# Later weight fetches at two stage ends, and expert transposes one expert ahead instead of two

### Which function is being tuned?

```python
# layer 0
x = layernorm(x + sliding_window_attention(x))        # 16 heads, window 128
x = layernorm(x + quantised_cross_attention(x, ctx))  # rows of q, k, v, probabilities rounded to 8 bits
x = layernorm(x + gelu_ffn(x))                        # 512 -> 2048 -> 512
# layer 1
x = layernorm(x + state_space(x))                     # conv over time, 16 states per channel, scan
x = layernorm(x + linear_attention(x, ctx))
x = layernorm(x + moe(x))                             # shared expert + top 2 of 8 experts, hidden 256
```

### Which lines change?

self_attention issues the next stage's fetch one step later, after its seventh store instead of its sixth. state_space issues its seventh store before the fetch instead of after it. cross_output writes the order of its bias additions differently. experts turns and copies the input one expert ahead of its use instead of two, with the same buffers.

```diff
@@ self_attention, SyncE
-                if isinstance(n, int) and n == B - 2:
+                if isinstance(n, int) and n == B - 1:
                     ahead.fetch(sp)
                     sp.wait_ge(stored, ONE + 32)
                     ahead.fetch_inputs(sp)
@@ cross_output, GpSimd
             add_bias(0)
-            add_bias(1)
             for n in range(B):
+                if n + 1 < B:
+                    add_bias(n + 1)
                 inverse_root(g, ln, n)
-                if n + 2 < B:
-                    add_bias(n + 2)
@@ state_space, SyncE
                     sp.dma_start(flat(held[:, :, :]), flat(xs[s][:, :, :])).then_inc(held_in, 16)
+                if post:
+                    sp.wait_ge(y_done, ONE + n)
+                    sp.dma_start(tokens(x_out, n - 1), y[:, :, :]).then_inc(stored, 16)
                 if static and n == B - 1:
                     wait_filled(sp, q, 0, GATE + 1)
                     ahead.fetch(sp)
+                    sp.wait_ge(stored, ONE + 16)
                     ahead.fetch_inputs(sp)
-                if post:
-                    sp.wait_ge(y_done, ONE + n)
-                    sp.dma_start(tokens(x_out, n - 1), y[:, :, :]).then_inc(stored, 16)
@@ experts, TensorE
                 turn(0)
-                turn(1)
                 for e in range(E):
                     expand(e)
-                    if e + 2 < E:
-                        turn(e + 2)
+                    if e + 1 < E:
+                        turn(e + 1)
                     if e == E - 1 and more:
                         pe.wait_ge(hid_ready, ONE + n * UPS + E)
                         turn_input(n + 1, 1 - s)
@@ experts, ScalarE
                 copy_turned(0)
-                copy_turned(1)
                 for e in range(E):
                     act.wait_ge(up_ps, ONE + n * UPS + e + 2)
                     if e >= 2:
                         act.wait_ge(hid_ready, ONE + n * UPS + e)
                     act.activation(flat(act1[e % 2][:, :, :]), flat(up1[(e + 1) % 2][:, :, :]), ACT.Silu)\
                         .then_inc(act_ready, 1)
-                    if e + 2 < E:
-                        copy_turned(e + 2)
+                    if e + 1 < E:
+                        copy_turned(e + 1)
```

### What did one profiled run look like?

The page is one execution under the profiler, slowest core; times in us unless marked ns, Lnnn a source line. Parts: engine busy times, 40 slices in busy tenths (PEclk is TensorE's granted clock), DMA queues, the critical chain, the costliest instruction groups (busy, mean ns, idle before and its releaser), DMA issues. The chain is left out here.

```text
span 3276.5 us, 51834 instructions
## 1 busy us (share of the span) xinstructions
PE 2911.2 (89%) x19136; PEld 1909.8 (58%) x19136; DVE 2047.5 (62%) x2551; ACT 1527.8 (47%) x2911; POOL 1007.0 (31%) x937
## 2 busy tenths in 40 slices
PE   7999688788888888869999899999985999989998
PEld 5666355434444444436666677777763556657776
DVE  4788544589999999670111099999998223324444
ACT  3444211288999998641221276666662111114443
POOL 0000044346666665430000067656666000000000
PEclk9999799889999999889999999999996999989999
DMA  2010322268888888640003111111113611200000
GB/s 87 27 39 26 106 62 69 56 132 168 157 169 168 169 169 181 154 158 14 26 26 125 46 46 53 52 52 52 46 46 101 100 35 38 65 20 14 26 26 27
DMA packets 497941, 256.57 MB, mean 78 GB/s; under 512 B 412112, under 2 KB 449616, under 8 KB 496208
## 3 DMA queue, kind: packets, MB, share of 16 engines
q1 hardware_dynamic: 487456, 247.66, 29.9%
q0 software_dynamic: 10288, 6.29, 1.3%
HBM read 121.65 MB, written 33.69 MB: 47 GB/s over the span
## 5 line engine op out<-in xcount | busy, mean ns | idle before, releaser
L1063 DVE TENSOR_REDUCE xh_top<-xh_seen 128x1 f32<-128x512 f32 (+1 forms) x768 | 632.1, 863 | 59.3 <-PE xh_seen L965 45.5
L1035 ACT ACTIVATE xh_prob<-xh_sc,xh_bias,xh_scale 128x1024 int16<-128x1024 f32 (+1 forms) x512 | 610.0, 1201 | 77.7 <-PE xh_sc L965 73.9
L1929 POOL TENSOR_TENSOR ss_state<-ss_du,ss_b_all 128x1024 f32<-128x1024 f32 x128 | 376.0, 2944 | 264.7 <-PE ss_turned L1649 188.1
L965 PE MATMUL xh_seen<-xh_kT,xh_qT 96*128 96x512 bf16 x1024 | 358.0, 392 | 78.4 <-DVE xh_top L1063 76.0
L1969 DVE TENSOR_TENSOR_SCAN ss_state<-ss_decay,ss_state 128x1024 f32<-128x1024 f32 x128 | 377.4, 2949 | 34.4 <-ACT ss_decay L1828 34.4
L965 PE MATMUL xh_sc<-xh_kT,xh_qT 96*128 96x512 bf16 x1024 | 314.2, 389 | 1.3 <-ACT xh_prob L1035 1.3
L1089 POOL CAST xh_probT<-xh_pairs 128x2048 int16<-128x2048 uint8 x128 | 241.8, 1889 | 17.2 <-DMA xh_pairs<-xh_prob 8.8
L1656 PE MATMUL ss_bank<-ss_xc,hold_w_conv 128*128 128x256 f32 x1024 | 237.7, 388 | 0.7 <-ACT ss_xc L1840 0.7
L965 PEld LDWEIGHTS xh_seen<-xh_kT,xh_qT 96*128 96x128 bf16 x1024 | 90.2, 98 | 240.4 <-DVE xh_top L1063 216.0
L1828 ACT ACTIVATE ss_decay<-ss_delta,ss_a 128x255 f32<-128x255 f32 x512 | 210.7, 496 | 25.9 <-DVE ss_state L1969 25.5
L1656 PEld LDWEIGHTS ss_bank<-ss_xc,hold_w_conv 128*128 128x128 f32 x1024 | 195.8, 195 | 29.0 <-ACT ss_xc L1840 1.1
(11 more groups left out here) (281 smaller groups left out, 4962.4 us busy)
## 6 DMA issues: line engine op xcount, KB each, us to landing
ss_b_all<-ss_states SPq DMA_DIRECT2D x8, 2048.0 KB, 7.2
xa_kT<-xp_kT SPq DMA_DIRECT2D x8, 768.0 KB, 6.0
xh_qT<-xa_qT SPq DMA_DIRECT2D x48, 128.0 KB, 3.3
xh_kT<-xa_kT SPq DMA_DIRECT2D x48, 128.0 KB, 3.3
sa_x<-in_x SPq DMA_DIRECT2D x8, 512.0 KB, 3.7
sa_y<-in_x SPq DMA_DIRECT2D x8, 512.0 KB, 4.7
x_after_self_attention<-sa_y_out SPq DMA_DIRECT2D x8, 512.0 KB, 3.0
xp_x<-x_after_self_attention SPq DMA_DIRECT2D x8, 512.0 KB, 6.6
```

What stands on the lines that cost most here:

```text
L965: ins = pe.matmul(out[:, c * D:(c + 1) * D], qT[s][:, t * P:(t + 1) * P], kT[s][:, at + c * D:at + (c + 1) * D], start=True, stop=True)
L1035: act.activation(out, scores, ACT.Exp, bias=bias[t % RING][:, :], scale=scale[s][:, t:t + 1], accum_out=total[s][:, half, t:t + 1]).then_i ...
L1063: ins = v.tensor_reduce(top[t % RING][:, k:k + 1], scores[:, 0:n], AX.X, ALU.max)\
L1929: g.tensor_tensor(state[k % RING][:, :, :], du[s][:, :, :], spread(b_all[s][:, k, :], KD), ALU.mult)\
```

### How fast was the old version?

| | before |
|---|---|
| median of 3 runs | 3278.29 us |
| time of the profiled execution | 3278.29 us |
| span of the profile | 3276.5 us |
| mean granted clock of TensorE | 0.947 |
| PE busy | 2911.2 us (89%) |
| DVE busy | 2047.5 us (62%) |
| ACT busy | 1527.8 us (47%) |
| POOL busy | 1007.0 us (31%) |

### Did it help?

| | before | after |
|---|---|---|
| median | 3277.65 us (4 runs) | 3316.51 us (4 runs) |
| lowest to highest | 3276.08 to 3280.80 us | 3316.19 to 3318.32 us |
| span of the profile | 3276.5 us | 3314.3 us |
| mean granted clock of TensorE | 0.947 | 0.946 |
| PE busy | 2911.2 us | 2918.7 us |

A forecast was written before the change was run, and what follows sets the result against it. The prediction took TensorE to bound the experts stage and summed 3278.3 + 20 (experts) + 13.5 (self-attention) + 1 (state space) = 3313 us. It predicted 3312 us, range 3300 to 3323.

The forecast's parts named there:

- the experts term: Experts stage: 22 us of new copy waits, 4 us for second turns, 6 us of VectorE waits gone; net +20 us.
- Bound: Experts: TensorE bounds the stage; each expand at experts 2 to 7 waits 0.46 us more for ScalarE's copy, 22 us.
- The first expert of a tile: Experts: each tile's second turn leaves the wait for the first copy, where it was hidden; 8 x 0.45 = 4 us.
- Self-attention: End of self_attention: the last residual load, behind the moved burst, lands at 412.3; next stage starts later, +13.5 us.
- State space: state_space: residual behind the burst lands near 2543.8, 3 us after its use, mostly hidden by the second-half wait; +1 us.
- Cross output: cross_output: GpSimd's order of bias additions comes out the same as before, so the stage should not move.
- The clock: TensorE: a lower clock after longer idle stretches may add a few us.

### Why the prediction held, and which term was mis-sized

The main cause of the 38.9 us (3277.65 to 3316.51 us) is a wait of TensorE for ScalarE's copy in the experts stage. With the turns one expert ahead, an expand needs the copy of a turn that was made just before it. Turn, then contract take TensorE 1.31 us; the turn's end and a copy of 1.02 us take 1.76 us. The period of an expert rose from 3.06 to 3.53 us. With the turns one expert ahead as the only change the kernel was 25.6 us slower. With that change and half of each copy left out, TensorE's order of work unchanged, the period was 3.10 us and the kernel within 0.4 us of the kernel before; 3.4 us of this comes from shorter first copies of each tile, for which TensorE waits in every version. So the time follows the copy's end: it was waited for, and the place of the turn by itself costs a few us at most. The second cause is a wait of VectorE at the end of self_attention, for a residual load that was issued behind the moved burst of weight and input loads: 14.3 us with that part alone.

The sum of the prediction had 34.5 us in it, 38.9 us were measured, and most of the difference is in the experts term.

- **Bound.** The prediction took TensorE as the bound of the experts stage and laid one expert of the old timeline out anew: 0.46 us of new wait for 6 experts of 8 tiles, 22 us. Measured from period to period: 0.47 us, which is 22.6 us over 48 experts. It held.
- **The first expert of a tile.** The second turn used to be hidden in the wait for the first copy; exposing it was put at 4 us. It held: the one expand that no turn stood before, the last of a tile, came 2.61 us after the expand before it (3014.17 to 3016.78) and now comes 3.52 us after it (2989.45 to 2992.97), 0.47 us of wait and about 0.45 us of turn. Against these 4 us the prediction took off 8 x 0.73 us for a wait on VectorE's third scaled input that goes. This is the term that was mis-sized: only 3 of the 8 tiles had that wait. The group of these transposes in the experts stage before shows 2.2 us of idle time in all, 3 x 0.73:

```profile
L109 PE MATMUL ex_tp<-ex_ident_b,ex_xe 128*128 128x128 bf16 x512 | 37.8, 219 | 2.2 <-DVE ex_xe L2528 2.2
```

One timeline stretch had been read as if every tile looked alike. The three are the tiles whose 32 shared matmuls were short: TensorE was done early there, and in the other tiles VectorE was ready in time. With 2.2 instead of 6 us the term for experts is 24 us instead of 20. The median rose by 25.6 us with this part alone. Between two profiled executions with shared matmuls of like length (425 and 428 ns) the stage took 364.3 us with this part and 340.1 us without it, 24.2 us more.
- **Self-attention.** Predicted was that the later burst pushes the last residual load back, that VectorE adds it at 412.3, and that the stage ends 13.5 us later. The load was issued at 401.98 (forecast about 402.2), VectorE added it at 412.27, and the next stage starts 13.2 us later; this part alone cost 14.3 us, with an interval of 9 to 20 us. With that one load issued ahead of the burst, and the burst as late as in the changed kernel, the cost was 0.6 us.
- **State space.** The prediction had the same mechanism at work here, with the wait hidden by TensorE's second half: +1 us. The load was forecast to be issued at 2533.5 and to land near 2543.8; with the state_space and cross_output parts alone it was issued at 2533.00 and VectorE added it at 2543.78. The times that the prediction names for this, those of its table, give only about 2528 for the issue: they leave out that the last input load of the fetch holds the queue for another 5.35 us, which the trace before shows. These two parts alone cost 0.8 us, which is nothing clear of noise at plus or minus 0.1%, 3.3 us. The first addition sat behind a wait of 15.97 us that the profile puts down to the load, but before the change it sat 12.75 us behind TensorE at the same place, so only 3.3 us of it were new, and most of those ran while TensorE worked on the second half; the second addition came 0.45 us later.
- **Cross output.** It was predicted not to move: the diff rewrites a loop and gives the same order of instructions. GpSimd's additions waited 43.1 us for loads before and after.
- **The clock.** The prediction left a few microseconds for a lower TensorE clock in longer gaps. From the router's first matmul to the end the granted clock was 0.96 before and 0.95 after, and the 32 shared matmuls of a tile rose from a mean of 413 ns to 425 ns, 2.5 us in all. That is not shown to come from the change: in the kernel with only self_attention's fetch moved, whose experts stage is as before, the clock was 0.95 too and they took 428 ns.

The last point, in the groups by line of that kernel (busy us, mean ns):

```profile
L117 PE MATMUL ex_up<-ex_xT,ex_s 128*128 128x256 f32 x256 | 67.0, 428 | 0.0
```

The parts, each timed alone, add up to 25.6 + 14.3 + 0.8 = 40.7 us against 38.9 us together; the intervals of the first two are each plus or minus about 5.6 us, so nothing speaks for an interplay.

The Trainium skill, ScalarE: Activation LUTs, section What ACT_TABLE_LOAD costs, has an activation with immediate scale and bias cost 186 ns and 0.833 ns per element. By that, the estimate for 1024 elements is 1.04 us and for 512 elements 0.61 us; the traces have 1.02 and 0.59 us. So the length of this copy could have been estimated from that page too; how much of it is waited for comes from the timeline alone.

The second cause is a matter of order in a queue: wherever a residual load was issued right behind a burst, it took 10.1 to 10.8 us from issue to landing, against 4.6 us for the last one of self_attention without a burst ahead of it, and it landed after the burst's last load (in the changed kernel at 412.3 against 411.0 us). The Trainium skill, DMA: Bandwidth & Descriptors, section Queues, rings and completion order, says that each DMA engine consumes the descriptors of a ring in order, though writes may complete out of order; the landings agree with the first half in so far as the load issued last landed last, and no run here shows the second.

### What carries over to other kernels?

The depth of a software pipeline is worth the time between producing a tile and needing it: lay out one period, count from the producer's start, and compare the consumer's earliest start with the end of the copy. Here a copy that ended at 3005.41 was first used at 3008.06 with two experts ahead, 2.65 us to spare; with one ahead the use waited about 0.46 us for it, in a stage whose timeline had shown no idle time there. When a bulk prefetch moves in a queue, look for the small loads issued behind it, and for the first use of each; put the small load ahead of the burst. Before multiplying a wait seen in one iteration by the number of iterations, compare it with its group's total in the view by line.

### What was not expected of the hardware?

The same 32 shared f32 matmuls of a tile, in the same program and place, took either about 7.6 or about 9.3 us from tile to tile. With ScalarE's wait for them as the measure, these are two tiles of the kernel before, after a table load of 1.28 us each:

```profile
2990.72 0.60 ACT L2480 ACTIVATE ex_shared<-ex_up 128x512 f32<-128x512 f32 x1 [6.30 <-PE ex_up L117]
...
3196.26 0.60 ACT L2480 ACTIVATE ex_shared<-ex_up 128x512 f32<-128x512 f32 x1 [7.99 <-PE ex_up L117]
```

The difference is 1.69 us, and it is one of TensorE's granted clock: over the shared matmuls of the short tile (2983.62 to 2990.69) it was 1.00, its level of 2.4 GHz, and over those of the long one (3187.86 to 3196.20) 0.84 on average, a part of them at 1.2 GHz. Of the seven tiles after the first, three were short ones in the profiled execution before and two in the one after; which ones they are shifts between profiled executions. In the kernel before and in three others whose experts stage is the same, that stage took 338.3, 338.4, 340.1 and 340.2 us, so a difference of 2 us between two single profiles says nothing about a change. What TensorE does before these matmuls (the router, with ScalarE's copies between) is the same in both kinds of tile, with the same waits of 0.41 us before the router's matmuls; what decides the clock was not tried.
